# Row layout of the q/k variances in a 64-wide-head attention stage: quarters with a made selector, against duplicated halves with a stored one

**Trace summary.** The page is one execution under the profiler, slowest core; times in us unless marked ns, Lnnn a source line. Parts: engine busy times, 40 slices in busy tenths (PEclk is TensorE's granted clock), DMA queues, the critical chain, the costliest instruction groups (busy, mean ns, idle before and its releaser), DMA issues. The chain is left out here.

```text
span 3422.1 us, 70518 instructions
## 1 busy us (share of the span) xinstructions
PE 3067.5 (90%) x26090; PEld 2525.4 (74%) x26090; DVE 2201.5 (64%) x4257; ACT 1695.6 (50%) x3085; POOL 803.5 (23%) x661
## 2 busy tenths in 40 slices
PE   7899999999898979989999699689999999993797
PEld 5777777877798968977777588567777777772686
DVE  4566655655666766667777566756575757567674
ACT  3344344444454435644455355556666666661364
POOL 1221122111112321112222211222222222221453
PEclk8999999999899989999999899899999999996799
DMA  5000000000100010010000110000000000003343
GB/s 160 10 6 6 3 6 6 6 4 7 43 24 21 0 47 0 0 50 0 0 0 0 36 35 24 29 7 0 0 0 0 0 0 0 0 13 115 84 131 69
DMA packets 64656, 80.66 MB, mean 24 GB/s; under 512 B 9666, under 2 KB 56514, under 8 KB 64308
## 3 DMA queue, kind: packets, MB, share of 16 engines
q1 hardware_dynamic: 58436, 71.13, 6.8%
q0 software_dynamic: 6144, 8.52, 1.3%
HBM read 66.80 MB, written 12.85 MB: 23 GB/s over the span
## 5 line engine op out<-in xcount | busy, mean ns | idle before, releaser
L916 POOL TENSOR_TENSOR L0a_prob<-L0a_prob 128x1024 f32<-128x1024 f32 x48 | 117.2, 2442 | 571.2 <-PE L0a_o L1276 571.2
L1023 ACT ACTIVATE L0a_prob<-L0a_st 128x512 f32<-128x512 f32 x256 | 138.7, 596 | 201.2 <-PE L0a_st L1243 174.6
L927 POOL TENSOR_TENSOR L3a_shift<-L3a_neg,L3a_mx 128x256 fp32r<-128x256 f32 x128 | 94.8, 741 | 534.8 <-DVE L3a_mx L1500 532.8
L1023 ACT ACTIVATE L3a_prob<-L3a_st 128x512 f32<-128x512 f32 x256 | 138.7, 596 | 128.4 <-PE L3a_st L1243 128.4
L1853 ACT ACTIVATE L2a_prob<-L2a_st 128x512 f32<-128x512 f32 x256 | 132.2, 603 | 115.8 <-PE L2a_st L1884 115.8
L1500 DVE TENSOR_REDUCE L0a_mx<-L0a_s 128x2 f32<-128x512 f32 x256 | 164.2, 682 | 39.4 <-PE L0a_s L1219 37.5
L1490 DVE SCALAR_TENSOR_TENSOR L3a_qk_lo<-raw,cols_sb,L3a_qk_hi 128x256 fp32r<-128x256 f32 x256 | 156.4, 650 | 36.5 <-ACT L3a_qk_hi L1014 36.5
L2116 DVE TENSOR_REDUCE L2a_mx<-L2a_s 128x2 fp32r<-128x512 f32 x256 | 163.4, 681 | 15.6 <-PE L2a_s L1884 15.6
L1500 DVE TENSOR_REDUCE L3a_mx<-L3a_s 128x2 f32<-128x512 f32 x256 | 163.6, 679 | 14.6 <-PE L3a_s L1219 14.6
L1439 DVE RECIPROCAL L0a_rsum<-L0a_sum 128x256 f32<-128x256 f32 x16 | 28.1, 1758 | 197.8 <-PE L0a_sum L1291 176.2
L1439 DVE RECIPROCAL L3a_rsum<-L3a_sum 128x256 f32<-128x256 f32 x16 | 28.1, 1757 | 174.2 <-PE L3a_sum L1291 155.2
(11 more groups left out here) (619 smaller groups left out, 11427.0 us busy)
## 6 DMA issues: line engine op xcount, KB each, us to landing
raw<-in_moe_w SPq DMA_DIRECT2D x16, 1024.0 KB, 6.1
x_sb<-in_x SPq DMA_DIRECT2D x1, 4096.0 KB, 25.2
L0a_gate<-gate_rows SPq DMA_DIRECT2D x32, 128.0 KB, 3.8
L0m_gate<-gate_rows SPq DMA_DIRECT2D x32, 128.0 KB, 3.8
L2a_gates<-gate_rows SPq DMA_DIRECT2D x2, 2048.0 KB, 9.8
L2m_gate<-gate_rows SPq DMA_DIRECT2D x32, 128.0 KB, 3.8
out_x<-x_sb SPq DMA_DIRECT2D x1, 4096.0 KB, 17.1
token_rows<-x_sb SPq DMA_DIRECT2D x1, 4096.0 KB, 29.5
```

Source lines behind the costliest of these rows:

```text
L916: nc.gpsimd.tensor_tensor(both[:, :, :, 0:N], both[:, :, :, 0:N], both[:, :, :, N:2 * N], ALU.add).then_inc(halves_done, 1)
L927: nc.gpsimd.tensor_tensor(shift[:, u % 4, :, :, :], neg64[:].unsqueeze(1).unsqueeze(1).to_broadcast([P, 2, TT, 64]), mx[:, u % 2, :, :].un ...
L1023: A(prob[:, u % 4, h, :], st_ps[u % 2][h][:], ACT.Exp, scale=64 ** -0.5).then_inc(p_done, 1)
```

**Timings so far.**

| what | value |
| --- | --- |
| time, median of 3 runs | 3423.95 us (3423.63 to 3428.12) |
| profiled execution: time, span | 3423.95 us, 3422.1 us |
| busy TensorE (PE) matmul | 3067.5 us, 90% |
| busy PE weight load (PEld) | 2525.4 us, 74% |
| busy VectorE (DVE) | 2201.5 us, 64% |
| busy ScalarE (ACT) | 1695.6 us, 50% |
| busy GpSimd (POOL) | 803.5 us, 23% |

**Computes.**

```python
def _ln(x, g, b):
    m = jnp.mean(x, axis=-1, keepdims=True)
    v = jnp.var(x, axis=-1, keepdims=True)
    return (x - m) * jax.lax.rsqrt(v + EPS) * g + b
...
h = _ln(x, ln1_g, ln1_b) + shift
qkv = (h @ Wqkv.T).reshape(b, n, 3, H, HD)          # H, HD = 16, 64
q = _ln(qkv[:, :, 0].transpose(0, 2, 1, 3), qn_g, qn_b)
k = _ln(qkv[:, :, 1].transpose(0, 2, 1, 3), kn_g, kn_b)
v = qkv[:, :, 2].transpose(0, 2, 1, 3)
scores = jnp.einsum('bhnd,bhmd->bhnm', q, k) / jnp.sqrt(jnp.float32(HD))
attn = jax.nn.softmax(scores, axis=-1)
o = jnp.einsum('bhnm,bhmd->bhnd', attn, v)
x = x + o.transpose(0, 2, 1, 3).reshape(b, n, H * HD) @ Wout.T
```

**Modification.** Each tile's variance now goes to both halves of the bank: rows 0 to 63 and rows 64 to 127 hold the same values, tiles with even and odd number in the two quarters of each half. The selector is a slice of the stored `pair_sel` that puts two tiles a call into their rows, so `variances` is called four times a batch, with two tiles and four matmuls a call, and `var_sel`, `low_half` and `sign_q` are gone. The rounded part of 1/std stays in the upper rows of `rq` (a plain copy of all 128), and the remainder is a subtraction over rows 64 to 127 alone. The fill of `spread_q` takes four transfers of eight rows in place of eight of four.

```diff
--- before.py
+++ after.py
@@ -789,8 +789,7 @@
             lnv, rstdq = prob[:, 3, 0, :], prob[:, 3, 1, :]
             rq = [sb("rq", [P, 512], F32R)[:], shift[:, 2:4, :, :, :].rearrange("p s h t q -> p (s h t q)")]
             spread_q = sb("spread_q", [P, U * P], F32R)
-            eps_col, var_sel = sb("eps_col", [P, 1]), sb("var_sel", [P, 2, 32])
-            low_half, sign_q = sb("low_half", [P, 1]), sb("sign_q", [P, 1])
+            eps_col = sb("eps_col", [P, 1])
         else:
             o_raw = sb("o_raw", [P, PAIRS, 512])[:]
         if gated:
@@ -813,7 +812,7 @@
             consts = sem("consts")
             raw_done, sq_done, var_done, lnv_done, rstdq_done, rqhi_done, rqlo_done = (
                 sem(x) for x in ("raw", "sq", "var", "lnv", "rstdq", "rqhi", "rqlo"))
-            scale_done, qn_done, sel_made = sem("scale"), sem("qn"), sem("sel_made")
+            scale_done, qn_done = sem("scale"), sem("qn")
 
         pieces = []
         for half in range(2 * gated):
@@ -826,7 +825,7 @@
         v_stage = [prob[:, 3, :, :].rearrange("p h n -> p (h n)"), o_stage]
         block = ctx.enter_context(nc.Block())
         spread32, spread_q32 = (o_raw[:, 2 * j:2 * j + 2, :].rearrange("p c n -> p (c n)") for j in range(2))
-        SPREADS = 128 + 128 * qknorm
+        SPREADS = 128 + 64 * qknorm
 
         @block.sync
         def _(sp):
@@ -846,11 +845,11 @@
                     at_row = 32 * q + PAIRS * low
                     sp.dma_start(spread32[at_row:at_row + PAIRS, :], by_sum[q]).then_inc(spread_in, 16)
             if qknorm:
-                by_var = heads.rearrange("(r e h) n -> e r h n", e=4, h=2)
-                for low in range(2):
-                    for e in range(4):
-                        at = 32 * e + 16 * low
-                        sp.dma_start(spread_q32[at:at + 4, :], by_var[e].rearrange("r h n -> r h n")).then_inc(spread_in, 16)
+                by_var = heads.rearrange("(r e h) n -> e r h n", e=2, h=2)
+                for half in range(2):
+                    for e in range(2):
+                        at = 64 * half + 32 * e
+                        sp.dma_start(spread_q32[at:at + U, :], by_var[e].rearrange("r h n -> r h n")).then_inc(spread_in, 16)
             for n in range(2):
                 if n:
                     sp.wait_ge(wo_done, 1)
@@ -916,11 +915,6 @@
                 nc.gpsimd.tensor_tensor(both[:, :, :, 0:N], both[:, :, :, 0:N], both[:, :, :, N:2 * N], ALU.add).then_inc(halves_done, 1)
 
             if qknorm:
-                nc.gpsimd.memset(var_sel[:], 0.0).then_inc(sel_made, 1)
-                gated_wait(sel_made, 1)
-                for r in range(2):
-                    for at in (2 * r, 16 + 2 * r):
-                        nc.gpsimd.tensor_copy(var_sel[:, r, at:at + 2], g["pair_sel"][:, 30:32]).then_inc(sel_made, 1)
                 gated_wait(made, 2 + 2 * PAIRS)
                 def shift_of(i, u):
                     gated_wait(mx_done, 2 * (U * i + u) + 2)
@@ -989,15 +983,15 @@
                         act.wait_ge(on_done, PAIRS * (i - 1) + c - PAIRS + 1)
                     A(raw[:, c, 0:N], qk_bank(c)[:, 0:N], ACT.Identity, scale=col("qn_g2"))
                     A(raw[:, c, N:2 * N], qk_bank(c)[:, N:2 * N], ACT.Identity, scale=col("kn_g2")).then_inc(raw_done, 1)
-                    if c == 4:
-                        act.wait_ge(var_done, 2 * i + 1)
+                    if c >= 4:
+                        act.wait_ge(var_done, (U // 2) * i + (c - 4) // 2 + 1)
                     elif c == 0 and not first:
                         act.wait_ge(sums_done, i)
                     A(sq[:, c % 4, :], qk_bank(c)[:], ACT.Square).then_inc(sq_done, 1)
 
                 def norm_rows(half):
 
-                    act.wait_ge(var_done, 2 * i + half + 1)
+                    act.wait_ge(var_done, (U // 2) * i + 2 * half + 2)
                     if half:
                         act.wait_ge(rqlo_done, 2 * i + 1)
                     elif first:
@@ -1006,7 +1000,7 @@
                     act.wait_ge(lnv_done, 2 * i + half + 1)
                     A(rstdq, lnv, ACT.Exp, scale=-0.5).then_inc(rstdq_done, 1)
                     act.wait_ge(rstdq_done, 2 * i + half + 1)
-                    A(rq[half], rstdq, ACT.Identity, scale=sign_q[:]).then_inc(rqhi_done, 1)
+                    A(rq[half], rstdq, ACT.Copy).then_inc(rqhi_done, 1)
 
                 def qn_high(u):
                     act.wait_ge(qn_done, U * i + u + 1)
@@ -1080,7 +1074,7 @@
             if qknorm:
                 nc.scalar.preload_act_table_set("natural_log_exp_and_others")
             x_hi(0)
-            act.wait_ge(rows_made, 4 if qknorm else 2)
+            act.wait_ge(rows_made, 2)
             for n, (_, src, hi, _) in enumerate(pieces):
                 act.wait_ge(landed[n], 16)
                 A(hi, src, ACT.Copy).then_inc(hi_done, 1)
@@ -1161,18 +1155,18 @@
 
                 def variances(r):
 
-                    pe.wait_ge(sq_done, U * i + 4 * r + 4)
-                    if r == 0 and first:
-                        pe.wait_ge(sel_made, 5)
+                    pe.wait_ge(sq_done, U * i + 2 * r + 2)
                     if r == 0 and not final:
                         pe.wait_ge(xm_done, i + 2)
                     elif r == 0:
                         pe.wait_ge(rsum_done, i)
-                    else:
+                    elif r == 2:
                         pe.wait_ge(lnv_done, 2 * i + 1)
-                    for e in range(4):
-                        last = mm(sum_ps[32 * e:32 * e + 32, :], var_sel[:, r, :], sq[:, e, :],
-                                  start=(r == 0), stop=(r == 1), skip_group_check=True)
+                    for half in range(2):
+                        for e in range(2):
+                            at = 64 * half + 32 * e
+                            last = mm(sum_ps[at:at + 32, :], g["pair_sel"][:, 30 - 2 * r:62 - 2 * r], sq[:, (2 * r + e) % 4, :],
+                                      start=(r == 0), stop=(r == U // 2 - 1), skip_group_check=True)
                     last.then_inc(var_done, 1)
 
                 def values(n):
@@ -1321,6 +1315,7 @@
                     qk(4)
                     last_project(0)
                     variances(0)
+                    variances(1)
                     last_over(2)
                     qk(5)
                     last_over(3)
@@ -1330,10 +1325,11 @@
                     qk_scale(1)
                     qk(7)
                     qk_scale(2)
+                    variances(2)
                     if first:
                         pe.wait_ge(wv_done, 2)
                     values(0)
-                    variances(1)
+                    variances(3)
                     qk_scale(3)
                     scores(0)
                     last_project(2)
@@ -1506,7 +1502,7 @@
                 def rq_low(half):
 
                     dve.wait_ge(rqhi_done, 2 * i + half + 1)
-                    V.scalar_tensor_tensor(rq[half], rstdq, low_half[:], rq[half].bitcast(F32), ALU.mult, ALU.add).then_inc(rqlo_done, 1)
+                    V.tensor_tensor(rq[half][64:128, :], rstdq[64:128, :], rq[half][64:128, :].bitcast(F32), ALU.subtract).then_inc(rqlo_done, 1)
 
                 def last_over(n):
                     if not first:
@@ -1590,10 +1586,6 @@
             V.tensor_reduce(low_row[:], g["ident"][:].rearrange("p (q r) -> p q r", r=32)[:, :, PAIRS:2 * PAIRS], AX.XY, ALU.add).then_inc(rows_made, 1)
             dve.wait_ge(rows_made, 1)
             V.tensor_scalar(sign[:], low_row[:], -2.0, 1.0, ALU.mult, ALU.add).then_inc(rows_made, 1)
-            if qknorm:
-                V.tensor_reduce(low_half[:], g["ident"][:].rearrange("p (q r) -> p q r", r=32)[:, :, 16:32], AX.XY, ALU.add).then_inc(rows_made, 1)
-                dve.wait_ge(rows_made, 3)
-                V.tensor_scalar(sign_q[:], low_half[:], -2.0, 1.0, ALU.mult, ALU.add).then_inc(rows_made, 1)
             moments(0)
             normalise(0)
             modulate(0)
```

**After the run.** New time over old: 1.0053, so slower.

The changed kernel takes 3445.08 us (3440.4 to 3447.58, 4 runs) against 3425.28 us before (3423.63 to 3428.12, 4 runs in all): the ratio is 1.0053, 95% interval 1.0039 to 1.0068, so it is slower by about 20 us. Three more executions of the changed kernel on record took 3442.0, 3442.72 and 3445.04 us, inside the same range.

What follows compares the result with a forecast made beforehand. TensorE was taken to set the pace in L3a. From 3424 us, +23 us over 16 batches (+1.45 us each) and -1.5 us at the stage's start gave about 3446 us, range 3434 to 3455.

Steps and rivals of the forecast that it cites:

- TensorE bounds the stage: In L3a attention, TensorE sets the pace: busy 53.46 us of a 57 us stretch, VectorE and ScalarE about 37 us each.
- Two more calls, priced at 0.9 and 1.0 us: In each L3a batch, variances called four times instead of twice, all in TensorE's own order: +1.9 us a batch.
- The price by calls: Each added variances call, with the same four matmuls, priced from an old call's 1.0 us; the second estimated at 0.9 us.
- The last call's wait: Before the batch's last variances call, a 0.34 us wait for the last square, to be covered by a third call.
- The gap ahead of the first scale matmul: After the row norms: Ln about 0.3 us later, TensorE 0.9 us later, so about 0.1 us of gap closes.
- the shortened steps: The plain copy on ScalarE and half-height subtraction on VectorE get shorter, but TensorE does not wait for them.
- The start of the stage: At L3a's start, four small transfers, four copies and two small VectorE steps are dropped: about -1.5 us once.
- The net of a batch: Each L3a batch: 1.9 - 0.45 = about +1.45 us, +23 us over 16 batches.
- The rival of a faster kernel: More short TensorE waits behind the row norms; nearly 2 us close per batch, about 3416 us; faster given 0.03.

**Why the prediction was right, and where its steps were off.**

The main cause, outright: TensorE sets the pace in this stage, and matmuls with 32 output rows run side by side when they write different quarters of a bank, and one behind the other when they write the same one. Before, each of the eight tiles' variances went to one quarter, two tiles a quarter, so the reduction, in two calls of four matmuls a batch, held TensorE twice for about one matmul. With each tile in both halves, every quarter gets four tiles in four calls of four matmuls, and TensorE is held two matmuls longer: +0.87 us for the second call and +0.83 us for the third in each batch. A wait of 0.34 us behind them closes, and the batch goes from 56.28 to 57.65 us. Sixteen of these make 16 x 1.37 = 22 us; the start of the stage gives back about 2 us, and 20 us were measured (3425.28 to 3445.08 us; the stage alone went from 924.67 to 944.61 us in the two profiles).

1. **TensorE bounds the stage: right.** In a 57 us stretch before, it was busy 53.46 us. Two changes of matmul work that no wait covered came back whole in the batch: the second call left out gave 0.85 us, and four matmuls more in the old kernel's first call cost 0.87 us (56.28 to 57.15 us a batch, 3425.10 to 3438.75 us, ratio 1.0037).

2. **Two more calls, priced at 0.9 and 1.0 us: right as a sum, the one of 1.0 us sized too high.** They cost 0.87 and 0.83 us, 1.70 in place of 1.9. The 1.0 us is the distance from a call that stands alone to the matmul behind it. The third call was put between two matmuls that already stood 0.49 us apart, and these are now 1.32 us apart. Why a call costs less there than its distance alone was not tried.

3. **The price by calls was right, but its reason was not given, and a price by matmuls would have been wrong.** The prediction took each new call at the length of an old one, since both hold four matmuls; it did not say why four take the time of one. With half of the matmuls left out in three of the four calls, the batch took 57.57 us, where 56.35 was expected from a price by matmuls. With the same two matmuls a call sent to one quarter, it took 60.17 us. The duplicates as such cost next to no time; what costs is that a tile fills two quarters, so that only two tiles share a call. The Trainium skill, page "TensorEngine Tiling (Array Packing)", section "Tiling Modes", lists four tiles of 128 rows by 32 columns and says that different tiles can load weights and multiply in parallel. The traces agree: 0.99 us for a call with four matmuls in four quarters, 0.99 us with two in two, 1.83 us with two in one. The matmuls of one quarter also write the same words of the bank in these calls. That the rows and not the words set them in line is read from another place of the old kernel, where eight matmuls of 64 output rows and 256 columns, four to each half of a bank but only two to the same words, took 1.87 us, about four times the 0.44 us that one more matmul of 256 columns in a quarter adds; no run varied it alone.

4. **The last call's wait is covered by the third call: right.** It was 0.34 us, and it came back as 0.36 us when the third call was left out; that gave only 0.43 us (57.65 to 57.22 us a batch).

5. **The gap ahead of the first scale matmul was to close by 0.1 us: wrong.** This matmul spreads 1/std, which ScalarE rounds and whose remainder VectorE computes. The prediction held that TensorE comes 0.9 us later and the norms only 0.3 us later. ScalarE's part bears that out: its Ln started 1.63 us behind the start of the first call before (2367.38 - 2365.75) and 2.00 us after (2371.30 - 2369.30):

```profile
2371.30 0.69 ACT L999 ACTIVATE L3a_prob<-L3a_sum,L3a_eps_col 128x512 f32<-128x512 f32 x1 [0.26 <-PE L3a_sum L1168]
```

But ScalarE is not what the matmul waits for last. That is VectorE's remainder, and on VectorE it stands behind a multiply which itself waits for a TensorE matmul behind the added call. So the whole chain moved with TensorE, the gap stayed, and it grew by 0.06 us, because the subtraction over 64 rows starts 0.72 us after the multiply where the old step over 128 rows started after 0.60. The prediction's sentence that TensorE does not wait for the shortened steps was wrong for this one; with ScalarE's multiply by a sign column and VectorE's step over 128 rows put back, the batch took 57.59 us in place of 57.65.

6. **The start of the stage: -1.5 us predicted, about -1.95 us found**, from the first transposes of the stage to the third (72.90 to 72.32 us with one longer batch in it). No run varied the dropped transfers and steps one by one, but the traces show the path. Before its first batch ScalarE copies the selectors that the transfers bring in, and waits for the last of them, the sixteenth before and the twelfth after:

```profile
2183.78 1.06 ACT L1091 ACTIVATE L3a_spread<-raw 128x1024 fp32r<-128x1024 f32 x1 [2.93 <-DMA raw<-in_spread_L3a]
...
2190.90 1.06 PE L1174 MATMUL L3a_sum<-L3a_prob,L3a_var_sel 128*32 128x512 f32 x8 [1.12 <-ACT L3a_prob L996]
```

```profile
2183.08 1.06 ACT L1085 ACTIVATE L3a_spread<-raw 128x1024 fp32r<-128x1024 f32 x1 [0.84 <-DMA raw<-in_spread_L3a]
...
2190.88 1.92 PE L1168 MATMUL L3a_sum<-L3a_prob,pair_sel_sb 128*32 128x512 f32 x16
```

The copy starts 7.63 us behind the stage's first transposes before and 5.55 us after, ScalarE's squares follow, and TensorE's wait of 1.12 us for a square ahead of its first call no longer shows. The two kernels with the old transfers waited 2.93 and 2.97 us for them, the six with the new ones 0.84 to 1.39 us. So the four dropped transfers are the likely source. That the first call now needs the squares of two tiles and not of four may have part in it; the two were not told apart.

The net of a batch was predicted as +1.45 us and came out as +1.37: calls too dear by 0.2 us, gap and waits too generous by about 0.1. The rival of a faster kernel, nearly 2 us of waits closing in each batch, did not show; the waits that closed came to 0.34 us.

**What to carry to other kernels.**

Price a group of narrow matmuls by the deepest quarter of the bank, not by how many there are: spread independent results over all four quarters, and think twice before a layout that stores each result twice to save steps on other engines, as here it doubled the depth on the engine that sets the pace. A step on a path beside the bottleneck may well be shorter and bring nothing; look first at what the bottleneck's next instruction waits for last. Read costs from the length of a repeated batch where whole runs spread more than the effect.

**What the runs showed that I had not expected.**

- Leaving out half of the matmuls of a call changed its length by nothing that the trace resolves (0.99 us with eight records, 0.98 to 0.99 us with four), while the same four records in one quarter took 1.83 us.
- On VectorE a subtraction over 64 partitions of 512 elements took 0.69 us, no less than a tensor-tensor operation over 128 partitions (0.68 to 0.69 us). Around it the instructions also started 0.72 us apart, where neighbours of 128 partitions started 0.60 to 0.67 us apart. Each of the two starts 0.03 us after the end of the one before it, so that nothing overlaps. Why was not tried: the operation, the number of partitions and the partition at which it starts (64 in place of 0) changed together.
